# Spreads of ids over all 128 partitions, and the identity loaded behind the small tables

**Profile.** The page is one execution under the profiler, slowest core; times in us unless marked ns, Lnnn a source line. Parts: engine busy times, 40 slices in busy tenths (PEclk is TensorE's granted clock), DMA queues, the critical chain, the costliest instruction groups (busy, mean ns, idle before and its releaser), DMA issues.

```text
span 56.5 us, 936 instructions; the slowest of 8 cores (54.7 to 56.5 us)
## 1 busy us (share of the span) xinstructions
PE 50.3 (89%) x338; PEld 40.8 (72%) x338; DVE 36.6 (65%) x86; ACT 16.3 (29%) x43; POOL 37.5 (66%) x53
## 2 busy tenths in 40 slices
PE   4999589999999999990999799999999999779960
PEld 2335085999777798430989698999999989659910
DVE  1079600554568958999999999999995999004100
ACT  1906940002397891040010101010181041114040
POOL 2048899888888998888889888888896900000000
PEclk9999955555999999999999999999999999999999
DMA  0849998999300000000000000000000000000000
GB/s 0 71 76 217 266 302 243 292 346 334 78 7 16 2 6 6 6 6 6 5 7 5 6 6 6 6 5 16 1 6 6 6 6 0 0 0 0 0 0 0
DMA packets 2955, 3.35 MB, mean 59 GB/s; under 512 B 707, under 2 KB 2056, under 8 KB 2952
## 3 DMA queue, kind: packets, MB, share of 16 engines
q1 hardware_dynamic: 2100, 3.07, 20.1%
q0 software_dynamic: 832, 0.21, 4.2%
q10 hardware_dynamic: 20, 0.02, 0.1%
HBM read 3.30 MB, written 0.00 MB: 58 GB/s over the span
## 4 chain that ended last, share of the span: by engine, by line
PE 62%; DVE 18%; DMA 10%; ACT 2%; issue 2%; SPq 1%; DVEq 0%
PE wide L417 22%; DVE prod L317 13%; PE wide L471 12%; PE turned L462 10%; DMA tbl_sb<-in_small_tbl 10%; PE wide L462 7%; PE wide L477 7%; DVE wide L308 6%; PE turned L402 3%; ACT feat L580 1%; PE wide L484 1%; SPq L240 1%; SPq L241 1%; PE turned L484 1%; ACT h L622 1%
## 5 line engine op out<-in xcount | busy, mean ns | idle before, releaser
L262 POOL DMA_INDIRECT emb<-in_tbl,cols_i x26 | 26.5, 1019 | 7.0 <-issue 4.4
L317 DVE TENSOR_TENSOR prod<-emb 128x192 f32<-128x192 f32 (+25 forms) x52 | 22.4, 474 | 2.1 <-DMA emb<-in_tbl,cols_i 0.5
L417 PE MATMUL wide<-tbl_sb,onehot 128*128 128x128 f32 (+1 forms) x76 | 13.8, 347 | 0.8 <-DMA tbl_sb<-in_small_tbl 0.8
L417 PEld LDWEIGHTS wide<-tbl_sb,onehot 128*128 128x128 f32 x76 | 12.4, 241 | 2.3 <-DMA tbl_sb<-in_small_tbl 1.1
L462 PE MATMUL turned<-consts_sb,prod 128*128 128x128 f32 (+1 forms) x80 | 10.2, 280 | 1.6 <-DVE prod L317 1.5
L462 PEld LDWEIGHTS turned<-consts_sb,prod 128*128 128x128 f32 (+1 forms) x80 | 9.3, 191 | 2.6 <-DVE prod L317 2.2
L274 POOL MEMSET spacer<- 128x448 f32 x22 | 10.8, 489 | 0.0
L308 DVE COPY_PREDICATED wide<-bits,wide 128x128 f32<-128x128 int32 (+7 forms) x17 | 7.2, 451 | 4.2 <-PE wide L417 4.1
L471 PE MATMUL wide<-feat,w_sb 128*128 128x128 f32 x64 | 8.5, 278 | 0.7 <-ACT feat L580 0.7
L471 PEld LDWEIGHTS wide<-feat,w_sb 128*128 128x128 f32 x64 | 7.7, 192 | 1.1 <-ACT feat L580 1.1
L580 ACT COPY feat<-turned 128x128 f32<-128x128 f32 (+1 forms) x6 | 1.6, 266 | 14.2 <-PE turned L462 14.2
(11 more groups left out here) (35 smaller groups left out, 21.1 us busy)
## 6 DMA issues: line engine op xcount, KB each, us to landing
w_sb<-in_w SPq DMA_DIRECT2D x1, 1024.0 KB, 10.5
tbl_sb<-in_small_tbl SPq DMA_DIRECT2D x2, 256.0 KB, 5.7
w_sb<-in_w SPq DMA_DIRECT2D x1, 512.0 KB, 11.2
tbl_sb<-in_small_tbl SPq DMA_DIRECT2D x1, 480.0 KB, 7.3
emb<-in_tbl,cols_i POOLq DMA_INDIRECT x26, 2.6
tbl_sb<-in_small_tbl SPq DMA_DIRECT2D x1, 192.0 KB, 6.0
tbl_sb<-in_small_tbl SPq DMA_DIRECT2D x1, 160.0 KB, 7.4
consts_sb<-in_consts SPq DMA_DIRECT2D x1, 69.5 KB, 3.3
```

The costliest lines, as they stand in the source:

```text
L262: nc.gpsimd.indirect_dma_start(out=emb[:, t, LARGE_PLACE[f] * D:(LARGE_PLACE[f] + 1) * D], out_offset=None, in_=tables[f], in_offset=bass. ...
L317: return nc.vector.tensor_tensor(prod[:, t0:t1, r:r + m, :], a, b, ALU.mult)
L417: last = nc.tensor.matmul(cand[:, t * (banks_of[r] // T) + b, s, :], onehot[:, f, t * P:(t + 1) * P], tbl_sb[:, OFF[f]:OFF[f] + WIDTH[f]], ...
```

**Timings so far.**

| what | value |
| --- | --- |
| median of 3 runs | 59.26 us |
| profiled execution, its time | 59.19 us |
| profiled execution, span of the slowest core (core 3) | 56.5 us |
| spans, cores 0 to 7 | 56.3, 55.3, 56.3, 56.5, 56.1, 56.5, 56.4, 54.7 us |
| mean granted TensorE clock, cores 0 to 7 | 1.00, 1.00, 1.00, 0.94, 0.97, 1.00, 0.97, 0.999 |
| busy on core 3: PE, VectorE, ScalarE, GpSimd | 50.3, 36.6, 16.3, 37.5 us |
| granted clock on core 3, 6 to 14 us | 0.79, then 0.50 |
| landing of the constants (69.5 KB) after issue | 3.3 us |

**Task.**

```python
e = stack([tbl_f[ids[:, f]] for f in range(32)], axis=1)     # 2048 x 32 x 16
row, col = pairs (i < j) of the 32 fields                     # 496 pairs
z = sum(e[:, row, :] * e[:, col, :], axis=2)
h = concatenate([z, dense_ctx], axis=1)                       # 512 wide
h = maximum(h @ W_top1 + b_top1, 0)                           # 512
h = maximum(h @ W_top2 + b_top2, 0)                           # 256
y = h @ W_top3
```

**Patch.**

`rows_low` and the selector grow from 19 to 128 partitions. GpSimd clears `rows_low` first, so that the rows below the 19 of ids are zero, and VectorE writes the ids only after that. The spread matmul then reads 128 rows instead of 19. The constants are loaded in two parts: the row numbers, biases and last weights at the old place in the queue, the 128 columns of the identity behind the five loads of small tables and ahead of the weights. TensorE waits for the identity before the first `turn`.

```diff
--- before.py
+++ after.py
@@ -118,9 +118,9 @@
             return ctx.enter_context(nc.semaphore(name))
 
         rows_i = sb("rows_i", [S, B], i32)
-        rows_low = sb("rows_low", [S, B], bf16)
-        field_gap = sb("field_gap", [S, S], i32)
-        select_row = sb("select_row", [S, S], bf16)
+        rows_low = sb("rows_low", [P, B], bf16)
+        field_gap = sb("field_gap", [P, S], i32)
+        select_row = sb("select_row", [P, S], bf16)
         table_load = sb("table_load", [P, 1])
         spacer = sb("spacer", [P, T * L * SPACER])
         cols_i = sb("cols_i", [P, T * F], i32)
@@ -155,11 +155,11 @@
         def bank(b):
             return wide[:, b * BANK:(b + 1) * BANK]
 
-        cols_in, rows_in, consts_in = sem("cols_in"), sem("rows_in"), sem("consts_in")
+        cols_in, rows_in, consts_in, ident_in = sem("cols_in"), sem("rows_in"), sem("consts_in"), sem("ident_in")
         tbl_in = [sem(f"tbl_in{r}") for r in range(len(rounds))]
         w1_in, w2_in, dense_in = sem("w1_in"), sem("w2_in"), sem("dense_in")
         gathered = [[sem(f"gathered{t}_{f}") for f in range(L)] for t in range(T)]
-        low_made, low_ready = sem("low_made"), sem("low_ready")
+        low_cleared, low_made, low_ready = sem("low_cleared"), sem("low_made"), sem("low_ready")
         gap_ready, select_ready = sem("gap_ready"), sem("select_ready")
         bits_ready = sem("bits_ready")
         ids_spread = sem("ids_spread")
@@ -238,11 +238,12 @@
         @block.sync
         def _(sp):
             sp.dma_start(cols_i[:, :], ids_cols).then_inc(cols_in, 16)
-            sp.dma_start(consts_sb[:, :], consts).then_inc(consts_in, 16)
+            sp.dma_start(consts_sb[:, P:], consts[:, P:]).then_inc(consts_in, 16)
             for r in range(len(rounds)):
                 f = FIRST[r]
                 cols = slice(OFF[f], OFF[f] + rounds[r][0] * rounds[r][1] * D)
                 sp.dma_start(tbl_sb[:, cols], small_tbl[:, cols]).then_inc(tbl_in[r], 16)
+            sp.dma_start(ident, consts[:, 0:P]).then_inc(ident_in, 16)
             sp.dma_start(w1_sb[:, :, :], w1.rearrange("(k p) n -> p k n", p=P)).then_inc(w1_in, 16)
             sp.dma_start(w2_sb[:, :, :], w2.rearrange("(k p) n -> p k n", p=P)).then_inc(w2_in, 16)
 
@@ -256,6 +257,9 @@
         def _(pool):
 
             nc.gpsimd.iota(field_gap[:, :], pattern=[[1, S]], base=0, channel_multiplier=-1).then_inc(gap_ready, 1)
+
+
+            nc.gpsimd.memset(rows_low[:, :], 0.0).then_inc(low_cleared, 1)
 
             def gather(t, f):
                 c = T * S + t * L + f
@@ -282,7 +286,8 @@
             dve.wait_ge(rows_in, 16)
             nc.vector.tensor_single_scalar(rows_i[:, :], rows_i[:, :], P - 1, ALU.bitwise_and).then_inc(low_made, 1)
             dve.wait_ge(low_made, 1)
-            nc.vector.tensor_copy(rows_low[:, :], rows_i[:, :]).then_inc(low_ready, 1)
+            dve.wait_ge(low_cleared, 1)
+            nc.vector.tensor_copy(rows_low[0:S, :], rows_i[:, :]).then_inc(low_ready, 1)
 
             def make_onehot(j):
                 fs = fields_of(j)
@@ -399,7 +404,7 @@
             def spread(j):
 
                 for i, f in enumerate(fields_of(j)):
-                    last = nc.tensor.matmul(spread_bank(j)[:, i * B:(i + 1) * B], select_row[:, f:f + 1].to_broadcast([S, P]),
+                    last = nc.tensor.matmul(spread_bank(j)[:, i * B:(i + 1) * B], select_row[:, f:f + 1].to_broadcast([P, P]),
                                             rows_low[:, :], start=True, stop=True)
                 last.then_inc(ids_spread, 1)
 
@@ -487,6 +492,7 @@
 
 
             stay_warm(WARM_LOOKED, turned[1])
+            pe.wait_ge(ident_in, 16)
             both = T * len(BOTH)
             for i in range(both + 1):
                 turn(i)
```

**Predicted.** The prediction took TensorE's look-ups (core 3) and GpSimd's gathers (core 4) to bound the kernel. With the gathers unmoved, 56.2 us of span plus 2.7 us beyond it gave 58.9 us, range 57.5 to 59.5 us.

**Effect.** The edit saved 1.3% of the run time.

The median is 58.94 us over 20 executions (57.55 to 60.66), against 59.09 us over 20 of the kernel before (58.4 to 59.99): 0.15 us less. The ratio of the compared executions is 0.987, with a 95% interval of 0.982 to 0.992: a gain of about 1%, inside the 2% that was called "within".

The account below looks back on a forecast made before the run.

Parts of the forecast that it names:

- within: Whole-kernel time staying within 2% of the kernel before, given chance 0.73; faster by over 2% had 0.22, slower 0.05.
- All cores reach the full clock early, some 2 us sooner through the 24 look-ups than core 3 had been.: TensorE's early look-ups: 128-row spreads count as full work, every core reaches 1.00 early, some 2 us sooner (4.95 - 2.94).
- The spreads take no longer, and the clearing and the identity's wait cost nothing.: Early spreads: same streamed columns, no longer; clearing falls into GpSimd's wait for column ids; identity is wanted only after look-ups.
- The gathers bound all cores afterwards.: GpSimd's row of gathers: they don't move, the last landing at 46.8 us on core 4, so early cores wait on them.
- The slowest core is one that loses the clock late.: End of the kernel: TensorE idles, some cores lose the clock; core 4 ends at 56.1 us, core 7 at 54.7.
- The sum, 56.2 + 2.7 = 58.9 us.: Whole kernel: 56.2 us of span plus the 2.7 us by which the profiled execution's time exceeds its span.
- If no core loses the clock, 57.4 us.: Whole kernel if no core falls late: 54.7 + 2.7 = 57.4 us, faster by 3%.

**Why the prediction was right.**

The main cause of the small outcome: the change makes TensorE faster early, but the cores then wait for GpSimd's gathers, which have not moved (the last lands at 46.74 us on core 4, 46.78 us before), and behind that wait most cores lose the clock for much of the last two layers. In the profile before the change, two of the three cores that the gathers bound lost the clock late, and none of the five that TensorE bound did. With eight matmuls of ones in those late waits and nothing else changed, all 80 measured core spans kept a clock of 0.998 or more, where 96 of 160 had come under 0.99; the mean slowest span fell from 56.52 to 55.46 us, and the median time from 58.94 to 58.13 us. What went away were the long executions; the quickest one did not get quicker (57.99 us, for 57.55 us without the added matmuls).

- *All cores reach the full clock early, some 2 us sooner through the 24 look-ups than core 3 had been.* The mechanism is right and the size too small. The 24 look-ups take 2.84 us on all eight cores; core 3 took 4.95 us at a granted clock of 0.50, the lower level of 1.2 GHz. Core 3 ends them 3.9 us sooner (10.79 for 14.73), as the eight look-ups ahead of them got faster too (1.16 for 2.08 us) and began earlier. With the 128-row spreads alone all eight cores took 2.84 us; with the identity moved alone, three cores were late into the look-ups by 2.4 us or more. The Trainium skill, "TensorE: Matmul & The Clock Gate", "What's actually happening", calls the throttled clock the default, which activity releases. The trace agrees that TensorE starts slowly and that work brings the fast pace, but not all work did: core 0 ran its first spreads at the slow pace both times, and was at the fast pace for the next matmuls only where those spreads had 128 rows.
- *The spreads take no longer, and the clearing and the identity's wait cost nothing.* Right. Four spreads at full clock take 0.60 us with 128 rows and 0.61 us with 19, and GpSimd waits 2.5 us for the column ids behind the clearing. The identity is on no core's chain at the end.
- *The gathers bound all cores afterwards.* Right. Every core's last chain is GpSimd's. With the first gather 1.07 us later, the cores that lost the clock ended 0.9 us later and those that kept it 0.4 us later.
- *The slowest core is one that loses the clock late.* Right, in 20 of 20 executions. A core that lost it ended at 55.74 us in the mean, one that kept it at 54.61 us, and 96 of 160 lost it.
- *The sum, 56.2 + 2.7 = 58.9 us.* The total is right to 0.1 us by luck, as both terms were mis-sized. The slowest span is 56.65 us in the median, 0.45 us more: the 56.2 us rest on core 4's 56.1 us, one core that lost the clock, where the slowest is the worst of about five. The time exceeds the slowest span by 2.25 us in the median, 0.45 us less than in the one execution it was read from. The errors cancel.
- *If no core loses the clock, 57.4 us.* Too low as a price: with the late fall removed the kernel took 58.13 us, with a slowest span of 55.46 us and not the 54.7 us of the one core that the price was read from.

Three things stay open. One is what decides whether a core loses the clock late: after the change TensorE's last four waits were 0.78, 0.35, 1.42 and 0.36 us on core 0, which kept it, and 0.81, 0.36, 1.44 and 0.35 us on core 3, which lost it. The second is whether the waits alone let it fall, or also the kind of work between them (16 matmuls that transpose products and one that transposes sums), as no run took the one without the other. The third is why the time exceeds the slowest span by two different amounts: 2.18 to 2.30 us in 15 executions of the changed kernel and 2.59 to 2.77 us in five, but 2.59 to 2.82 us in all ten with the added matmuls.

**What to carry to other kernels.**

On a program of eight cores, read the chain of every core before pricing a gain: here five were bound by TensorE and three by gathers, so removing the first bound could give only the difference to the second (56.3 to 56.5 us on four of the five, 54.7 us on the one gather-bound core that kept its clock). Here TensorE, made faster early, waited later for the gathers, and behind such waits most cores lost clock, so look at the granted clock and the pace of the last matmuls as well as at the wait. The time of such a program is that of the slowest of eight cores: count how many cores are hit (here about five of eight), and not only what one hit costs (here 1.1 us).

**What the runs showed of the hardware.**

- Behind matmuls that read 19 rows some cores were still at half pace, or fell back to it; behind matmuls that read 128 rows, of which 109 hold only zeros, none was. On core 0, where TensorE worked without a pause in both kernels, four matmuls of ones behind the spreads took 1.89 us after 19-row spreads and 1.05 us after 128-row ones. In the five profiles with 128-row spreads all 40 cores take 2.84 us for the 24 look-ups; in the two with 19-row spreads eight of 16 cores were late or slow, one of them (core 3 before the change) after it had already had the full clock.
- The clock column can read 1.00 where the pace is half: core 0 before the change shows 1.00 and 2.08 us for eight look-ups, and later look-ups of the same form take 1.16 us for eight. There the durations tell the pace, and the column does not.
- At the same columns, the 24 look-ups take 2.84 us with 128-row spreads around them and 2.94 us with 19-row ones, both at full clock. No run tells why.
- With memsets between gathers that were 0.11 us shorter (0.38 for 0.49 us), core 1 stalled by 6.4 us, in two waits of VectorE to which the profile gives no releaser on that core, and was the slowest of every execution, while core 6 ended at 52.5 us. The cause is open.
